# A delta-rule attention and mixture-of-experts kernel: first two chunks substituted one by one, zero fills and input loads later, plain rows for the last chunk

### What is the reference?

```
q, k, v, beta = x@Wq, x@Wk / norm, x@Wv, sigmoid(x@Wb)       # 4 heads, dk 128, dv 32
for t: pred = k_t^T S;  S += k_t (beta_t (v_t - pred))^T;  o_t = q_t^T S
x1 = layernorm(x + (rms(o) * norm_w * silu(x@Wg)) @ Wo)
top 2 of 8 experts by softmax(x1 @ gate^T), capacity 640 slots per batch and expert
out = layernorm(x1 + combine(w2_e (silu(w1_e d) * (w3_e d))))  # hidden 448
```

### Which lines change?

The pairs of chunks become groups: chunk 0 and chunk 1 are groups of their own, each on its 64 partitions, and from chunk 2 on two chunks are a group again. So there are nine solves in place of eight. Semaphore values follow. GpSimd's step 1 first makes `Vk` of chunk 0, then solves chunk 1. `V` has four places. On SP, x^T is loaded in steps 2, 5, 8 behind `send_blocks` (before 1, 3, 6 ahead of it), x in four parts in steps 3, 6, 10, 14 (before two in 2 and 5), and the first weights in step 17 (before: after the loop). The zero fills are issued in ScalarE's steps 6 and 7, six a step (before: four a step from step 4). GpSimd's `silu_of` stands ahead of `scatter`. The last chunk's rows are written plainly, not added, with a semaphore for each batch; the first slot load of batch 0 waits only for its own, and the wait for the stores of x1 moves to GpSimd, ahead of the first rows that are added to x1.

```diff
-YR, AR, VR = 4, 4, 3
+YR, AR, VR = 4, 4, 4
...
+def group_of(n):
+    return n if n < 2 else n // 2 + 1
+def chunks_in(q):
+    return (q,) if q < 2 else (2 * q - 2, 2 * q - 1)
+def rows_in(q):
+    return slice(64 * q, 64 * q + 64) if q < 2 else slice(0, P)
+def at_group(what, n):
+    if 0 <= n < NP and n == chunks_in(group_of(n))[-1]:
+        what(group_of(n))
...
             def send_inverse(q):
                 sp.wait_ge(solved, q + 1)
-                for k in range(2):
-                    wait(sp, xi_ld[k], 16 * q)
-                for k in range(2):
+                for n in chunks_in(q):
+                    k = n % 2
+                    wait(sp, xi_ld[k], 16 * (n // 2))
                     sp.dma_start(xi_d[k].rearrange("t (b r) c -> b t (r c)", r=16),
...
             def load_inverse(n):
-                sp.wait_ge(xi_st, 32 * (n // 2) + 32)
+                sp.wait_ge(xi_st, 16 * chunks_in(group_of(n))[-1] + 16)
...
             def load_blocks(n):
-                wait(sp, c2_out, n // 2)
+                if n > 1:
+                    sp.wait_ge(c2_out, group_of(n - 2) + 1)
...
             for p in range(NP + LAST):
                 at(load_blocks, p - 1)
+                if p in (3, 4):
+                    send_inverse(p - 3)
+                if p > 4:
+                    at_group(send_inverse, p - 2)
+                at(load_inverse, p - 3)
+                at(store_x1, p - 6)
+                at(send_blocks, p)
+                if p in (2, 5, 8):
+                    load_xT(1 + (2, 5, 8).index(p))
+                if p in (3, 6, 10, 14):
+                    load_xk((3, 6, 10, 14).index(p))
+                if p == NP + 1:
+                    load_weights(0, 0)
+                    load_weights(1, 1)
...
-            load_weights(0, 0)
-            load_weights(1, 1)
             sp.wait_ge(scat[0], 64 * (NP // 2))
-            sp.wait_ge(scat[1], 64 * (NP // 2))
-            sp.wait_ge(x1_st[0], 16 * (NP // 2))
-            sp.wait_ge(x1_st[1], 16 * (NP // 2))
+            sp.wait_ge(scat[1], 64 * (NP // 2 - 1))
             for n in range(4):
+                if n < B:
+                    sp.wait_ge(scat_last[n], 16 * TOPK)
                 load_slots(n, n % 2)
...
             def clear(p, i):
-                k = 4 * (p - 4) + i
+                k = 6 * (p - 6) + i
...
             def scale_blocks(q):
-                dve.wait_ge(den_ld, 32 * q + 32)
-                link(v.tensor_scalar(denp[:], denb[:], 1.0, None, ALU.add))
+                n, r = chunks_in(q)[-1], rows_in(q)
+                dve.wait_ge(den_ld, 16 * n + 16)
+                link(v.tensor_scalar(denp[r], denb[r], 1.0, None, ALU.add))
...
-                wait(dve, solved, q)
-                wait(dve, xi_st, 32 * q)
+                if q > 1:
+                    dve.wait_ge(solved, q)
+                    dve.wait_ge(xi_st, 16 * (n - 1))
...
                         g.indirect_dma_start(out=xs_d[:, :], out_offset=bass.IndirectOffsetOnAxis(ap=to, axis=0),
-                                             in_=x1[:, p % 2, j, k, :], in_offset=None, compute_op=ALU.add
-                                             ).then_inc(scat[p % 2], 16)
+                                             in_=x1[:, p % 2, j, k, :], in_offset=None,
+                                             compute_op=ALU.bypass if last else ALU.add
+                                             ).then_inc(scat_last[j] if last else scat[p % 2], 16)
...
             for p in range(NP + LAST):
-                at_pair(solve, p)
-                at(scaled_values, p - 1)
+                if p == 1:
+                    pool.wait_ge(solved, 1)
+                    scaled_values(0)
+                    pool.wait_ge(vk_out, 1)
+                at_group(solve, p)
+                if p == 1:
+                    pool.wait_ge(solved, 2)
+                if p > 1:
+                    at(scaled_values, p - 1)
+                at(silu_of, p - 2)
                 at(scatter, p - 4)
-                at(silu_of, p - 2)
+            for k in range(2):
+                pool.wait_ge(x1_st[k], 16 * (NP // 2))
```

More of the change, by code:

```diff
@@ L39 @@
 XT_CHUNKS = 4
+XK_CHUNKS = 4
 LV, ZA, CB, OB, MB = 3, 4, 5, 6, 7
@@ L63, in bank @@
     return PLACE[kind, n, part] % 3
-def at_pair(what, n):
-    if 0 <= n < NP and n % 2:
-        what(n // 2)
+def group_of(n):
[7 more added lines that the diff above has]
+        what(group_of(n))
 def at(what, n, *rest):
@@ L315, in build @@
         xT_ld = [sem(f"xT_ld{k}") for k in range(XT_CHUNKS)]
-        xk_ld = [sem(f"xk_ld{k}") for k in range(2)]
+        xk_ld = [sem(f"xk_ld{k}") for k in range(XK_CHUNKS)]
         xs_zero = sem("xs_zero")
@@ L395, in build @@
         scat = [sem("scat0"), sem("scat1")]
+        scat_last = [sem("scat_last0"), sem("scat_last1")]
         link_dve = sem("link_dve")
@@ L455, in load_xk @@
             def load_xk(k):
-                half = slice(k * NP // 2, (k + 1) * NP // 2)
+                some = slice(k * NP // XK_CHUNKS, (k + 1) * NP // XK_CHUNKS)
                 for b in range(B):
-                    sp.dma_start(xk[:, b, half, :], x_rows[:, b, half, :]).then_inc(xk_ld[k], 16)
+                    sp.dma_start(xk[:, b, some, :], x_rows[:, b, some, :]).then_inc(xk_ld[k], 16)
             blocks = ad_d.rearrange("b (k x) -> (b k) x", x=BLK)[:, 0:512].rearrange("b (r c) -> b r c", c=32)[:, :, 0:16]
@@ L499, in load_blocks @@
                 sp.dma_start(ssd[:, n % 3, :].unsqueeze(2), diagonal, allow_slow_non_contiguous=True).then_inc(ss_ld, 16)
[L501 to L516, removed]
             def load_weights(e, we):
@@ L527, in load_weights, with store_x1 @@
                              ).then_inc(w2_ld[we], 16)
+            def store_x1(p):
+                sp.wait_ge(x1_ready, p + 1)
+                sp.dma_start(tile_of(x1_d[0:NT * P], p), x1[:, p % 2, :, 0, 0:D]).then_inc(x1_st[p % 2], 16)
+            for p in range(NP + LAST):
+                at(load_blocks, p - 1)
+                if p in (3, 4):
[12 more added lines that the diff above has]
+                    load_weights(1, 1)
+            xs_n = xs_d[0:ROWS, :].rearrange("(n p i) d -> n p i d", p=P, i=CT)
             def load_slots(n, par):
@@ L747, in new_state @@
             def new_state(p):
-                pe.wait_ge(xk_ld[p * 2 // NP], 16 * B)
+                pe.wait_ge(xk_ld[p * XK_CHUNKS // NP], 16 * B)
                 pe.wait_ge(d_out, p + 1)
@@ L1056, in _ @@
                 at(queries_out, p - 6, 1)
+                clear(p, 1)
                 at(outputs_out, p - 7)
-                clear(p, 1)
                 at(t_diag, p - 6)
+                clear(p, 2)
                 at(head_norms, p - 7)
                 at(keys_out, p - 2, 0)
-                clear(p, 2)
+                clear(p, 3)
                 at(keys_out, p - 2, 1)
                 at(x64_diag, p - 6)
+                clear(p, 4)
                 at(values_out, p - 2)
-                clear(p, 3)
+                clear(p, 5)
             def turn(n, par):
@@ L1351, in _ @@
                 at(residues, p - 5)
-                at_pair(scale_blocks, p - 2)
+                at_group(scale_blocks, p - 2)
                 at(normalise, p - 6)
@@ L1477, in solve @@
                 pool.wait_ge(c2_out, q + 1)
+                r = rows_in(q)
                 for j in range(15):
                     m = 15 - j
-                    pr_ = prod[:, 0:m * (j + 1)].rearrange("p (i c) -> p i c", c=j + 1)
-                    link(g.tensor_tensor(pr_, bc(a16[:, j + 1:, j], 2, j + 1), bc(xs[:, 0, j, 0:j + 1], 1, m), ALU.mult))
-                    link(g.tensor_tensor(xs[:, 0, j + 1:, 0:j + 1], xs[:, 0, j + 1:, 0:j + 1], pr_, ALU.subtract))
+                    pr_ = prod[r, 0:m * (j + 1)].rearrange("p (i c) -> p i c", c=j + 1)
+                    link(g.tensor_tensor(pr_, bc(a16[r, j + 1:, j], 2, j + 1), bc(xs[r, 0, j, 0:j + 1], 1, m), ALU.mult))
+                    link(g.tensor_tensor(xs[r, 0, j + 1:, 0:j + 1], xs[r, 0, j + 1:, 0:j + 1], pr_, ALU.subtract))
                 apart(pool)
-                g.tensor_copy(xs[:, 1], xs[:, 0].rearrange("p r c -> p c r")).then_inc(solved, 1)
+                g.tensor_copy(xs[r, 1], xs[r, 0].rearrange("p r c -> p c r")).then_inc(solved, 1)
             def scatter(p):
+                last = p == NP - 1
                 pool.wait_ge(slot_ready, p + 1)
```

10 lines of the change are left out of this document (5 added, 5 removed).

### Where does the old version spend its time?

The page is one execution under the profiler, slowest core; times in us unless marked ns, Lnnn a source line. Parts: engine busy times, 40 slices in busy tenths (PEclk is TensorE's granted clock), DMA queues, the critical chain, the costliest instruction groups (busy, mean ns, idle before and its releaser), DMA issues.

```text
span 573.0 us, 18340 instructions
## 1 busy us (share of the span) xinstructions
PE 488.9 (85%) x6852; PEld 390.2 (68%) x6852; DVE 319.4 (56%) x1264; ACT 329.0 (57%) x901; POOL 323.2 (56%) x441
## 2 busy tenths in 40 slices
PE   6913999999999999999997970599999999999910
PEld 4602676666676666666666650599999999999910
DVE  4000436776758667676796784265456456545434
ACT  3503366677766786677774651265555555555466
POOL 3034061775747847578576457046777677667750
PEclk9976699999999999999999995599999999999975
DMA  3674524555254542544325227225455465453367
GB/s 88 206 207 93 131 26 104 82 73 50 22 68 45 67 38 34 67 50 64 36 30 77 31 29 138 75 40 104 88 89 104 55 122 99 55 119 33 33 114 207
DMA packets 137055, 45.77 MB, mean 80 GB/s; under 512 B 89488, under 2 KB 131472, under 8 KB 136976
## 3 DMA queue, kind: packets, MB, share of 16 engines
q1 hardware_dynamic: 114656, 29.60, 25.4%
q0 software_dynamic: 20736, 9.51, 18.4%
q10 hardware_dynamic: 1584, 5.59, 2.5%
HBM read 21.13 MB, written 23.55 MB: 78 GB/s over the span
## 4 chain that ended last, share of the span: by engine, by line
PE 76%; DMA 7%; POOL 7%; issue 3%; DVE 3%; ACT 2%; SPq 1%; POOLq 1%; ACTq 0%; DVEq 0%
PE ps L867 18%; PE ps L881 12%; PE ps L600 5%; PE ps L622 4%; PE ps L614 4%; PE ps L629 4%; POOL slots_in L1495 3%; PE ps L654 2%; PE ps L664 2%; PE ps L782 2%; PE ps L644 2%; PE ps L843 2%; PE ps L712 2%; POOL xs L1482 2%; PE ps L756 2%
## 5 line engine op out<-in xcount | busy, mean ns | idle before, releaser
L1525 POOL DMA_INDIRECT x_store<-xk,row x80 | 124.5, 1556 | 72.3 <-ACT xk L1088 52.8
L1495 POOL DMA_INDIRECT slots_in<-x,slot x64 | 101.4, 1584 | 30.5 <-issue 18.2
L1373 DVE TENSOR_TENSOR hb<-ps,hs 128x320 f32<-128x320 f32 (+1 forms) x128 | 62.9, 492 | 56.5 <-ACT hs L1080 56.0
L1080 ACT ACTIVATE hs<-ps 128x320 f32<-128x320 f32 (+1 forms) x128 | 55.9, 436 | 36.0 <-PE ps L867 35.3
L881 PE MATMUL ps<-w2s,hb 128*128 128x128 f32 x640 | 74.1, 275 | 0.0
L867 PE MATMUL ps<-xeTh,w13h 128*128 128x320 f32 x224 | 71.5, 319 | 1.7 <-DVE xeTl L1400 1.7
L881 PEld LDWEIGHTS ps<-w2s,hb 128*128 128x128 f32 x640 | 72.8, 192 | 0.0
L867 PE MATMUL ps<-xeTh,w13l 128*128 128x320 f32 x224 | 70.0, 312 | 0.0
L867 PE MATMUL ps<-xeTl,w13h 128*128 128x320 f32 x224 | 70.0, 312 | 0.0
L1481 POOL TENSOR_TENSOR prod<-a,xs 128x15 f32<-128x15 f32 (+7 forms) x120 | 32.4, 270 | 62.1 <-DVE xs L1254 53.4
L622 PE MATMUL ps<-xTs,Nq 128*128 128x256 f32 x128 | 36.1, 408 | 17.8 <-ACT V L927 17.4
(11 more groups left out here) (188 smaller groups left out, 987.3 us busy)
## 6 DMA issues: line engine op xcount, KB each, us to landing
slots_in<-zeros ACTq DMA_DIRECT2D x10, 520.0 KB, 5.5
xe<-slots_in SPq DMA_DIRECT2D x16, 325.0 KB, 2.9
w<-w_in SPq DMA_DIRECT2D x8, 448.0 KB, 4.1
xTs<-xT SPq DMA_DIRECT2D x4, 512.0 KB, 4.8
a_diag<-hb SPq DMA_DIRECT2D x64, 32.0 KB
xk<-x SPq DMA_DIRECT2D x4, 512.0 KB, 5.2
inv<-xs SPq DMA_DIRECT2D x16, 128.0 KB
xi<-inv SPq DMA_DIRECT2D x16, 128.0 KB, 3.5
```

The costliest lines, as they stand in the source:

```text
L1080: af(hs[to, s % 4, :], ps[src, HB[fill_of(s) % 5], 0:HALF], ACT.Silu).then_inc(hs_ready, 1)
L1373: v.tensor_tensor(hb[rows_, par, c, HALF * g:HALF * g + HALF], ps[rows_, at, 0:HALF], hs[rows_, s % 4, :], ALU.mult).then_inc(h_ready, 1)
L1495: g.indirect_dma_start(out=xs_d[:, :], out_offset=bass.IndirectOffsetOnAxis(ap=to, axis=0), in_=x1[:, p % 2, j, k, :], in_offset=None, com ...
L1525: g.indirect_dma_start(out=x1_d[:, :], in_=ye[:, par, i, :], in_offset=None, out_offset=bass.IndirectOffsetOnAxis(ap=row[:, par, i:i + 1], ...
```

### What were the times without the change?

| | |
|---|---|
| runs shown | 573.73, 577.92, 582.55 us; median 577.92 |
| profiled execution | 574.61 us, its span 573.0 us |
| TensorE busy | 488.9 us (85% of the span) |
| ScalarE, GpSimd, VectorE busy | 329.0, 323.2, 319.4 us |
| first inverse product (`z_32(0)`) | starts at 56.83 us |
| period of a chunk in the attention stage | 18.24 us |
| expert stage's matmuls | about 366 to 546 us |

### What was predicted before the run?

TensorE was taken as full in the steady part and expert stage, leaving the start and the last scatters. -14.5 + 1.0 - 0.9 - 3.9 = -18.3 us on 574.61 gives 556.3, plus 1.7 makes 558; range 551 to 567.

### Faster or slower?

New time over old: 0.964, so faster.

| | before | after |
|---|---|---|
| median of 10 runs each | 576.77 us (573.73 to 582.55) | 555.80 us (551.80 to 558.17) |
| profiled execution, span | 574.61, 573.0 us | 553.61, 551.9 us |
| TensorE busy | 488.9 us (85%) | 486.9 us (88%) |
| `z_32(0)` starts | 56.83 us | 41.00 us |
| the scatter that the first slot load waits for landed; first flip | 359.93, 363.03 us | 339.1, 342.61 us |

The ratio is 0.964, with a 95% interval of 0.9605 to 0.9677: faster. The forecast was 558 us. The profiled execution became 21.0 us shorter, where the prediction's sum had 18.3.

A forecast was written before the change was run, and what follows sets the result against it.

The forecast's parts named there:

- (1) Chunk 0 alone: Start: GpSimd begins solving chunk 0 at about 21.9 us, takes 11.2 us (bounds 5.6 and 11.2), ends at 33.1.
- (2) SP's queue: Start: SP, busy with the next chunks' stores and loads, reaches `send_inverse(0)` at about 34.0 us, later than the solve's 33.1.
- (3) Store and load: First inverse: store 3.3, load 3.1, VectorE 1.0, contention 1 us; `z_32(0)` at 42.3, gain 14.5 (bounds 39.5 to 46.2).
- (4) The fourth place: Values buffer: ScalarE no longer waits at 30.5, TensorE ready near 36.3 instead of 39.5, both under 42.3; no term.
- (5) The clock: TensorE idle 6 us before `z_32(0)`, so its clock should fall again; no term, 4.6 us more gain if not.
- rival B: Clock stays at 2.4 GHz over the shorter gap at the start: 4.6 us more gain, 553 us; chance 0.10.
- (6) Chunk 1: Chunk 1's own solve ends at 45.0, its inverse is in at 51.6 (worst 56.3), needed 57.6: not on the path.
- (7) The loads: Later loads of x^T and x at the start, covered by the wait for `z_32(0)`: no gain or cost.
- The zero fills: Moved to ScalarE steps 6 and 7, beside the inverse of chunks 2 and 3: cost 0 to 4 us, taken as 1.0.
- Rival D: Late fills hold GpSimd at `scatter(0)`, with the solve of chunks 4 and 5 behind it: slower, 584 us; chance 0.02.
- `silu_of`: Ahead of `scatter` on GpSimd near the stage's end, so chunk 14's `xh` runs shorter: 0.9 us gained (0 to 2.5).
- The end: Last scatters to first slot load: waiting for two gives 3.74 us, plain rows 0.2; together 3.9 (3.7 to 5.4).

### Why the prediction came out

The total was 2 us off, with the direction, the place (the start and the end of the attention stage) and the range right. The terms that were off mostly gave more than the sum had (T0 1.3 us, the fills up to 1.0, the end 0.8), so it did not come out by errors that cancel. By its own parts:

- **(1) Chunk 0 alone**: held. GpSimd began at 21.86 (predicted 21.9) and the substitution on 64 partitions took 11.26 us, the same as on 128.
- **(2) SP's queue**: missed. "34.0 decides" was wrong: SP was free at 32.6 and waited for the solve's end at 33.1. The blocks of chunk 1 and the loads behind them landed earlier than the sum put them. So a faster solve would have gained up to 0.5 us there (an estimate from 33.15 less 32.6), where the prediction said nothing. The idea behind it, that what stands ahead of `send_inverse(0)` sets T0 as soon as the queue is loaded, holds: with the fills early it set T0 (42.88), and with the split alone (44.17).
- **(3) Store and load**: 33.15 to 41.00 is 7.85 us, against 8.4 with the 1 for contention. The store took 3.12 (3.3) and the load 3.96 (3.1, so most of the 1 us fell there). T0 41.00 against 42.3 (its terms add up to 42.4): 0.85 us of that is step (2), 0.55 this one.
- **(4) The fourth place**: the wait of ScalarE is gone. TensorE was through at 32.86 and ScalarE's last output for it at 33.49, not 36.3: with no fills to issue, ScalarE was past the copy of values by 28.8, where the sum let it begin at 30.5. In the run with the split alone, which has three places, that output was done at 38.85, still before 41.00. That speaks for "cover, not a term"; the changed kernel with three places was not tried.
- **(5) The clock** fell and was 0.50 after T0, as forecast. The price of 4.6 us in rival B lies within what the runs show, 2.3 to 4.9 (4.65 against the changed kernel's own step). What the prediction did not say is that it need not reach the end: with early weights the median did not move.
- **(6) Chunk 1** was off the path: `z_32(1)` started with no wait.
- **(7) The loads** cost and brought nothing; putting them back changed nothing.
- **The zero fills** cost nothing that can be told, where 1.0 was taken: `z_32(1)` to `z_32(2)` took 18.21 us with no wait of TensorE, and the 0.49 up to `z_32(2)` lies in the step whose length changes with the clock. Their issues took 0.34 us and not 0.43. Taken out altogether they were not tried. The rule of the Trainium skill that the prediction weighed (DMA: Bandwidth & Descriptors, on issuing engines not being separate DMA queues) agrees with the run that put them back: from ScalarE's queue they held up SP's stores, 3.92 us where 1.69 was free. What the prediction drew from it, that moving them only moves the contention, was not so for nine of the eleven: TensorE waited for nothing beside them. The first two, issued at 34.56 and 35.02, do fly beside the store and load of the first inverse, and its load took 3.96 us where 2.8 is the shortest; what they cost was not measured alone.
- **Rival D** is real in kind. In the changed kernel the last fill, issued at 69.3, was in some 9 to 10 us ahead of the scatter (an estimate with the landing of 4.0 to 5.3 of the other fills), which is why it had not come.
- **`silu_of`** (0.9): the shape it spoke of came true (`xh` 0.46 us instead of 1.26), but TensorE still waited 2.73 us there, because the inverse of chunks 14 and 15 was in late: its solve ended at 285.42 and `xh` ran at 293.10. What the order gave back, 0.8 us, shows one chunk earlier, in the step from `z_32(12)` to `z_32(13)`. So the size was near and the place was not. Undoing the edit showed no loss in the median.
- **The end** (3.9): 4.66. The sum was near, the terms were not: plain rows were put at 0.2 and are worth 1.1 beside the split wait. The split by batch was put at 3.74; it is 3.57 with added rows, and 1.85 beside plain ones, since plain issues are shorter. The step that failed is "GpSimd's 1.57 for each issue I keep". The row nearest to a plain indirect store was not the added one. The Trainium skill's same page, Anatomy of one DMA, puts most of a transfer's fixed time on the receipt of the write, and the prediction took it that this receipt is the same for both kinds; the landing went from 3.38 to 2.38, so here the measurement decides.

What the experiments add is the attribution. The prediction counted 14.5 us for the split, with empty queues as its cover. By themselves the split gives 6.4 and the emptied queues (with the fourth place) 8.9 of T0; together they give 15.8, nearly their sum of 15.3. So the 14.5 was near as a total, but more than half of what was gained belongs to the cover and not to the split.

### What carries over to other kernels?

A chain of small stores and loads at the start of a kernel is priced by what else is in the queues, so clear its stretch of bulk transfers before, or together with, shortening it; then look which in-order queue (here SP) stands behind work of the next chunks. Where bulk work is moved, name the first in-order engine that waits for its landing: one step of ScalarE decided between nothing and 7 us of the median here. Time won early shows up at the end only if the later stage takes it, so measure each gain by marks along the stage as well as by the end.

### What did the runs show of the hardware that was not expected?

- A plain indirect row store held GpSimd for 0.96 us and landed in 2.3 to 2.4; with an add it was 1.56 and 3.3 to 3.4 for the same 128 rows.
- The substitution on half the partitions took as long as on all (11.26 and 11.2 us).
- Small stores of blocks took 1.69 us alone and up to 6.06 beside fills of 520 KB from another engine's queue and a load of x^T.
- TensorE stood 3.51 us in the middle of a group of matmuls with nothing to wait for, while weights were in flight, and 0.31 us with them later; another kernel with the weights in flight at the same place did not stand.
- After nearly the same gap at the start the granted clock was back at 1.00 by 47.4 us in one kernel (T0 41.44) and at 52 in another (T0 41.00), and the step to the next chunk took 18.05 and 20.40 us.
